# Layernorm, RNN and gated attention on one core: shifts spread through DRAM, more banks seeded by ScalarE, value sums on VectorE

## The chip, the cores and the metric

One NeuronCore of a Trainium2 chip runs the whole program. The metric is the time of one execution on the device in microseconds; the kernel before was run three times, 1688.15 to 1690.51 us, median 1690.17 us. The profile is of one further execution.

## The reference

The input x is 2 x 2048 x 256 in float32. A first half (layernorm, a tanh recurrence over 2048 steps, residual) is not touched by the change. The second half normalises the result and runs attention with gates:

```
q, k   = x @ Wq, x @ Wk                  # 8 heads of 64
wv     = top2_mask(x @ Ws) * sigmoid(x @ Ws)          # 8 heads x 5 experts
v      = einsum('bthe,btek->bhtk', wv, x @ Wv)        # value = weighed sum of 5 experts
probs  = softmax(q * scale @ k.T)        # 2048 x 2048 for each head
attn   = probs @ v
out    = einsum('bthe,bthk,ekd->btd', top2_mask(x @ Wd), attn, Wo);  x + out
```

So for each head the kernel needs the maximum of every row of scores (for a stable softmax), the scores again, their exponentials, the sums of these, and the product with v.

## The kernel before, in words

`attend` works on 8 pairs of heads (two heads fill the 128 partitions). A pair has 4 units, one for each chunk of 512 queries; a unit `u` has 16 steps, one for each tile of 128 keys. In all there are 32 units and 512 steps `g`; `j` is the step within its unit. Two steps make a block (named here by its even `j`: block 0, 2, ... 14). Every engine has its instructions written out in order, and semaphores tie them together.

In a block TensorE issues, in this order: the maxima products of one step (`maximum`, line 1015, into the single PSUM pair `mx_ps`), the transposed scores of both steps (`scores`, line 1054, into the pairs of banks `s_ps`), the second maxima product, the value products of the former block's two steps (`product`, line 1066), and then at most two other pieces of work, listed in `BESIDE`, in the banks which the first step's exponential has just left: a projection of q or k (line 997), the sums of a finished unit (1074), two transposes (1080, 1087), the spreading of the shifts (1023), in some units the output's transposes and products (1104, 1117).

The maxima are those of a later unit: `maxima_in` lets them run 16 + 4 steps ahead. VectorE reduces each to `tops` (line 898), and once a unit has all 16, to `shift`, the negated maximum of each query and head (line 903). The scores are computed with keys on partitions, so the shift must lie along the free axis, the same in every partition: `spread_shift` makes that with eight TensorE products against an identity, and ScalarE copies them to `shift_t` (`shift_over`, line 1212). A step's banks then get their shift in one of two ways. Where `seeded(g)` holds, ScalarE copies `shift_t` into the banks (`seed`, line 1205) and the scores accumulate on top. Otherwise TensorE writes it by a product with `pick` (`shifts`, line 1045). Even steps are seeded; an odd step is not when the block before had any beside work.

ScalarE in a block: it evacuates the former block's beside work (`keep` 1188, `keep_sums` 1218, `rows_over` 1230), computes the two exponentials (line 1199), then seeds the next block's steps. VectorE in a block: a maximum, the two additions of the probabilities' lower half (`add_low`, line 926), a maximum; in block 6 it first inverts the sums (932, 937). GpSimd adds the upper half (869), mixes the attention's output with its gates (843 to 854), and makes the values of the next pair, two tiles of keys at a time: two products with the gates (`values`, line 813) and three additions over the five experts (820, 826, 829). GpSimd has 8 such sets for a pair of heads, 64 in all; the first 8 come before the steps.

In the first half, lines 263 to 265 of VectorE compare router logits of experts `d` apart, in tensors whose innermost axis is the 5 experts. For `d` from 1 to 4 the innermost run has 4, 3, 2 and 1 elements, and the next run begins 5 elements later.

Of the kernel before, what the change touches and what calls it, by code (L numbers as in the profile page):

```python
# [489 lines left out]
LEAD = 20  # L490
# [14 lines left out]
def projection_in(g):  # L505

    p, s = divmod(g, PAIR)
    if p >= NP or s % UNIT not in (0, 6):
        return None
    what, q, n = (("k", p + 1, 0), ("k", p + 1, 1), ("q", p, 3), ("k", p + 1, 2),  # L510
                  ("k", p + 1, 3), ("q", p + 1, 0), ("q", p + 1, 1), ("q", p + 1, 2))[s // UNIT * 2 + (s % UNIT == 6)]
    return (what, q, n) if q < NP else None


def turned_in(g):

    u, j = divmod(g, UNIT)
    if UNIT + 1 <= u < UNIT + 9 and j in (8, 10):
        return 2 * (u - UNIT - 1) + (j == 10)
    if u in (NU - 2, NU - 1) and j in (0, 6, 10):  # L520
        return JT + 3 * (u - NU + 2) + (0, 6, 10).index(j)
    return None


def projected_in(g):
# [4 lines left out]
    return None  # L530

# [10 lines left out]
for _g in range(0, STEPS, BLOCK):  # L542
# [23 lines left out]
def seeded(g):  # L566

    n, second = divmod(g, BLOCK)
    return n > 0 and not (second and BESIDE[g - 1 - BLOCK])
# [11 lines left out]
def attend(nc, dram, wq, wk, wo, ident, gates, out):  # L581
    parked = nc.dram_tensor("acc_dram", [NCH, P, 4 * XV], F32, kind="Internal").ap()

    with ExitStack() as ctx:
# [19 lines left out]
        shift = sb("shift", [P, 2, 4, 2], F32R)  # L604
# [11 lines left out]
        mixed_v = sb("mixed_v", [P, 2, 2, E, DH])  # L616
# [17 lines left out]
        shift_ready, shift_turned, shift_in, seed_in = sem("shift_ready"), sem("shift_turned"), sem("shift_in"), sem("seed_in")  # L634
# [6 lines left out]
        xv_in, v_link, v_ready = [sem(f"xv_in{n}") for n in range(3)], sem("v_link"), sem("v_ready")  # L641
# [15 lines left out]

        def shift_banks(u):

            return s_pair[next(pair_of(g) for g in BESIDE if ("shift", u) in BESIDE[g])] if u else mx_ps  # L660
# [34 lines left out]
        with nc.Block() as block:  # L695

            @block.sync
            def _(sp):
# [11 lines left out]
                def load_values(t):  # L710
                    p, n = divmod(t, JT // 2)
                    if t >= 3:
                        sp.wait_ge(v_ready, t - 2)
# [15 lines left out]
                def store_rows(f):  # L729
# [3 lines left out]
                    for s2 in range(2):  # L733
                        sp.dma_start(rows[b, 2 * j + s2], y[f % 2][s2 * C:(s2 + 1) * C, :]).then_inc(out_in[f % 2], 16)

# [16 lines left out]
                for g in range(STEPS + 4):  # L752
# [9 lines left out]
                    if s == 18 and p + 2 < NP:  # L762
                        sp.wait_ge(projected, PROJECTIONS["q", p, 3] + 1)
                        load_weights(p + 2)
                    if j == 15 and UNIT - 3 <= u <= UNIT:
# [17 lines left out]
            def _(pool):  # L783
# [12 lines left out]
                v_links, o_links = [0], [0]  # L796
# [5 lines left out]
                def values(t, part):  # L802

                    p, n = divmod(t, JT // 2)
                    j0 = p // PAIRS * JT + 2 * n
                    m = mixed_v[:].rearrange("p j h e d -> p (j h) e d")
                    to = v_sb[p % 2][:, 2 * n:2 * n + 2].rearrange("p j h d -> p (j h) d")
                    if part == 0:
                        pool.wait_ge(xv_in[t % 3], 16 * (t // 3 + 1))
                        if t:  # L810
                            pool.wait_ge(v_ready, t)
                        for j in range(2):
                            linked(e.tensor_tensor(mixed_v[:, j],  # L813
                                                   xv_c[t % 3][:, j].unsqueeze(1).to_broadcast([P, 2, E, DH]),
                                                   gates[:, j0 + j, p % PAIRS * 2:p % PAIRS * 2 + 2, :]
                                                   .unsqueeze(3).to_broadcast([P, 2, E, DH]), ALU.mult),
                                   v_link, v_links)
                    elif part == 1:
                        pool.wait_ge(v_link, v_links[0])
                        linked(e.tensor_tensor(m[:, :, 0:4:2, :], m[:, :, 0:4:2, :], m[:, :, 1:4:2, :], ALU.add),  # L820
                               v_link, v_links)
                    elif part == 2:
                        pool.wait_ge(v_link, v_links[0])
                        if p >= 2:
                            pool.wait_ge(av_step, PAIR * (p - 1))
                        linked(e.tensor_tensor(to, m[:, :, 0, :], m[:, :, 2, :], ALU.add), v_link, v_links)
                    else:
                        pool.wait_ge(v_link, v_links[0])
                        e.tensor_tensor(to, to, m[:, :, 4, :], ALU.add).then_inc(v_ready, 1)
# [41 lines left out]
                for t in range(JT // 2):  # L871
                    for part in range(4):
                        values(t, part)
                for g in range(STEPS + BLOCK):
# [4 lines left out]
                    if g < STEPS and p < NP - 1:  # L879
                        t = (p + 1) * (JT // 2) + 2 * (s // UNIT)  # L880
                        if j < 4:
                            values(t, j)
                        elif j in (4, 5, 6, 13):
                            values(t + 1, (4, 5, 6, 13).index(j))
                    if 7 <= j <= 12 and u:
                        mix(u - 1, (j - 7) // 3, (j - 7) % 3)
# [5 lines left out]
            def _(eng):  # L892
                v = nc.vector

                def maximum(m):
# [3 lines left out]
                    if m % UNIT == UNIT - 1:  # L899
                        if u >= 2:  # L900
                            eng.wait_ge(shift_turned, u - 1)
                        eng.wait_ge(mx_free, m + 1)
                        v.tensor_reduce(shift[:, u % 2], tops[:, u % 2].rearrange("p i c h -> p i h c"), AX.X, ALU.max,
                                        negate=True).then_inc(shift_ready, 1)

                def add_low(g):
# [5 lines left out]
                    if j == 1:  # L912
                        if g == 1:
                            eng.wait_ge(shift_in, 1)
                        else:
# [10 lines left out]
                    v.tensor_tensor(to[:], x, former, ALU.add).then_inc(lo_added, 1)  # L926

# [19 lines left out]
                for m in range(UNIT):  # L947
                    maximum(m)
                for g in range(0, STEPS + BLOCK, BLOCK):
# [3 lines left out]
                    if j == 6 and u:  # L953
# [5 lines left out]
                    for m in maxima_in(g + 1) if g < STEPS else ():  # L959
                        maximum(m)  # L960
                inverse(NU - 1)
# [4 lines left out]
            def _(pe):  # L966
# [6 lines left out]
                def beside_read(what, of):  # L973
# [9 lines left out]
                    elif what == "shift":  # L983
                        pe.wait_ge(shift_in, of + 1)
# [16 lines left out]
                def maximum(m):  # L1001
                    u, i, c = m // UNIT, m % UNIT // NCH, m % NCH
                    p = u // NCH
                    if m == UNIT:
                        pe.wait_ge(shift_in, 1)
# [13 lines left out]
                def spread_shift(u, h):  # L1019

                    pe.wait_ge(shift_ready, u + 1)
                    for i in range(4):
                        ins = mm(shift_banks(u)[:, h, i * P:(i + 1) * P], shift[:, u % 2, i, h:h + 1].to_broadcast([P, P]),
                                 ident_r[:], start=True, stop=True)
                    if h:
                        ins.then_inc(shift_turned, 1)

                def shifts(g):
                    u, j = divmod(g, UNIT)
                    if j == 0:  # L1030
                        pe.wait_ge(shift_in, u + 1)
# [44 lines left out]

                def turn_sums(u):
                    pe.wait_ge(sums_kept, u + 1)
                    for i in range(4):
                        ins = nc.tensor.transpose(columns_bank(u)[:, i * P:(i + 1) * P], sums_t[:, i * P:(i + 1) * P],  # L1080
                                                  ident[:])
                    ins.then_inc(sums_turned, 1)
# [219 lines left out]
```

## Time and profile before

| | |
|---|---|
| median of 3 runs | 1690.17 us |
| profiled execution, its own time | 1687.83 us |
| span of its trace | 1686.0 us |
| busy, share of the span | PE 94%, GpSimd 77%, ScalarE 65%, VectorE 65% |
| mean granted clock of TensorE | 0.979 of full |

The span runs from the first instruction to the last; some 2 us lie around it. The first scores of the steps start 275.5 us into the span, the last ones at 1648.8 us. Engines are busy only where an instruction of theirs runs; PE's busy time is modelled and overlaps waits shorter than its pipeline.

### The profile page before, as it was taken

Reading aid. Unit: us, or ns where it says so; the run is one execution under the profiler, and the core shown is the slowest. Engines: PE = TensorE matmul, PEld = TensorE weight load, DVE = VectorE, ACT = ScalarE, POOL = GpSimd, SP = SyncE. Lnnn points to the kernel's source line nnn. Section 1 sums busy time; section 2 is a strip of 40 time slices with the busy share of each in tenths; the row PEclk is TensorE's granted clock in tenths of the full one; section 3 lists DMA queues with packets and bytes.
Section 4 is the critical chain, followed back from the end, with each engine's and each line's share of the span. In section 5 each row is a group of like instructions: output and inputs, shape, how many; then the busy total and the mean of one; then the engine's idle time right before and its main releaser. Section 6 shows DMA issues by size and latency. Waiting matters only on the chain. (4 is left out here: it accounts for less than half of the span.)

```text
span 1686.0 us, 24531 instructions
## 1 busy us (share of the span) xinstructions
PE 1591.4 (94%) x8203; PEld 696.2 (41%) x8203; DVE 1088.7 (65%) x1530; ACT 1091.4 (65%) x1397; POOL 1297.8 (77%) x1090
## 2 busy tenths in 40 slices
PE   6977746999999999999999999999999999999997
PEld 5974412333333333333333334444444443333443
DVE  7118845766767777766777666666666667777731
ACT  3323313777777777777777776666666667787773
POOL 1006349698889999999999988888888889977774
PEclk9988877999999999999999999999999999999999
DMA  3004542111111111111111121111211211000002
GB/s 122 0 2 122 174 140 87 48 41 41 41 48 41 41 42 47 41 41 41 48 57 57 57 77 58 32 61 59 67 57 55 62 40 41 30 1 1 13 17 66
DMA packets 64120, 89.29 MB, mean 53 GB/s; under 512 B 5312, under 2 KB 45312, under 8 KB 63488
## 3 DMA queue, kind: packets, MB, share of 16 engines
q1 hardware_dynamic: 64000, 87.79, 16.6%
q8 instruction: 63, 1.03, 0.2%
q14 instruction: 57, 0.47, 0.1%
HBM read 67.32 MB, written 20.45 MB: 52 GB/s over the span
## 5 line engine op out<-in xcount | busy, mean ns | idle before, releaser
L898 DVE TENSOR_REDUCE tops<-mx_ps 128x2 f32<-128x1024 f32 x512 | 625.4, 1222 | 356.5 <-PE mx_ps L1015 355.8
L869 POOL TENSOR_TENSOR sum_hi<-sum_hi,probs 128x512 f32<-128x512 f32 x448 | 570.4, 1273 | 101.6 <-ACT probs L1199 88.8
L1199 ACT ACTIVATE probs<-s_ps 128x1024 f32<-128x1024 f32 x512 | 518.1, 1024 | 184.5 <-PE s_ps L1054 114.1
L1054 PE MATMUL s_ps<-q_s,k_s 64*128 64x512 f32 x2048 | 519.8, 597 | 0.4 <-ACT s_ps L1205 0.4
L1066 PE MATMUL av<-probs,v_sb 128*64 128x512 f32 x2048 | 495.8, 605 | 0.0
L1015 PE MATMUL mx_ps<-k_hi,q_hi 64*128 64x512 f32 x1024 | 323.0, 627 | 21.2 <-DVE tops L898 20.0
L1205 ACT ACTIVATE s_ps<-shift_t 128x1024 f32<-128x1024 f32 x327 | 330.2, 1024 | 8.1
L926 DVE TENSOR_TENSOR sum_ps<-probs,sum_ps 128x512 f32<-128x512 f32 x416 | 287.2, 690 | 27.1 <-ACT probs L1199 7.6
L1066 PEld LDWEIGHTS av<-probs,v_sb 128*64 128x64 f32 x2048 | 124.2, 136 | 281.3 <-issue 183.5
L1054 PEld LDWEIGHTS s_ps<-q_s,k_s 64*128 64x128 f32 x2048 | 183.8, 186 | 89.7 <-ACT s_ps L1205 46.3
L813 POOL TENSOR_TENSOR mixed_v<-xv_c,gates 128x640 f32<-128x640 f32 x128 | 158.4, 1259 | 65.1 <-DMA xv_c<-xv_dram 63.9
L1015 PEld LDWEIGHTS mx_ps<-k_hi,q_hi 64*128 64x128 f32 x1024 | 96.7, 185 | 243.2 <-DVE tops L898 152.8
L843 POOL TENSOR_TENSOR mixed_o<-o_rows,chosen 128x640 f32<-128x640 f32 x128 | 158.5, 1259 | 9.0 <-ACT o_rows L1230 8.6
L199 POOL TENSOR_SCALAR xn<-x_sb,sm 128x256 f32<-128x256 f32 x32 | 42.0, 1326 | 145.0 <-DVEq L290 145.0
L1045 PE MATMUL s_ps<-shift_t,pick 64*128 64x512 f32 x370 | 121.2, 651 | 0.1
L997 PE MATMUL s_ps<-xc,w_pair 128*64 128x512 f32 x480 | 114.8, 599 | 0.0
L820 POOL TENSOR_TENSOR mixed_v<-mixed_v 128x512 f32<-128x512 f32 x64 | 81.5, 1273 | 0.7
L854 POOL TENSOR_TENSOR acc<-acc,mixed_o 128x640 f32<-128x640 f32 x48 | 74.3, 1548 | 0.2
L849 POOL TENSOR_TENSOR acc<-acc,mixed_o 128x640 f32<-128x640 f32 x48 | 74.0, 1543 | 0.2
L1045 PEld LDWEIGHTS s_ps<-shift_t,pick 64*128 64x128 f32 x370 | 35.3, 186 | 85.6 <-ACT q_s L1188 21.0
L435 ACT ACTIVATE h_t<-z,bias 128x128 f32 (+1 forms) x96 | 30.1, 364 | 57.6 <-PE z L330 56.5
L997 PEld LDWEIGHTS s_ps<-xc,w_pair 128*64 128x64 f32 x480 | 34.5, 138 | 69.0 <-issue 64.1
(120 smaller groups left out, 1286.8 us busy)
## 6 DMA issues: line engine op xcount, KB each, us to landing
xc<-x2t_dram SPq DMA_DIRECT2D x60, 512.0 KB, 4.2
xv_c<-xv_dram SPq DMA_DIRECT2D x64, 320.0 KB, 4.3
xv_dram<-tok_sb SPq DMA_DIRECT2D x32, 160.0 KB, 1.8
x_sb<-x SPq DMA_DIRECT2D x4, 1024.0 KB, 7.5
x_dram<-x_sb SPq DMA_DIRECT2D x8, 512.0 KB, 5.3
x2t_dram<-xn_t SPq DMA_DIRECT2D x8, 512.0 KB, 3.3
x<-x_dram SPq DMA_DIRECT2D x32, 128.0 KB, 3.6
out<-y SPq DMA_DIRECT2D x64, 64.0 KB, 2.0
```

The costliest lines, as they stand in the source:

```text
L813: linked(e.tensor_tensor(mixed_v[:, j], xv_c[t % 3][:, j].unsqueeze(1).to_broadcast([P, 2, E, DH]), gates[:, j0 + j, p % PAIRS * 2:p % PAI ...
L843: linked(e.tensor_tensor(mixed_o[:, j], o_rows[:, 2 * batch + j].unsqueeze(2).to_broadcast([P, 2, E, DH]), chosen[:, 2 * batch + j].unsque ...
L869: e.tensor_tensor(a, a0, x, ALU.add).then_inc(hi_added, 1)
L898: v.tensor_reduce(tops[:, u % 2, i, c, :], mx_ps[:], AX.X, ALU.max).then_inc(mx_free, 1)
L926: v.tensor_tensor(to[:], x, former, ALU.add).then_inc(lo_added, 1)
L997: ins = mm(bank_of(key)[half, :], w_pair[p % 2][:, k, 0 if what == "k" else 1, half], tokens[:, k, :], start=(k == 0), stop=(k == DC - 1))
L1015: ins = mm(mx_ps[:, h, :], q_hi[u % SLOTS][HALVES[h], i * P:(i + 1) * P], k_hi[p % 2][HALVES[h], c * CH:(c + 1) * CH], start=True, stop=True)
L1045: mm(s_ps[2 * pair_of(g) + h], pick[HALVES[h], :], shift_t[u % 2][HALVES[h], h, :], start=True, stop=False)
L1054: mm(s_ps[2 * pair_of(g) + h], k_s[p % 2][HALVES[h], j * P:(j + 1) * P], q_s[u % SLOTS][HALVES[h], :], start=False, stop=True, skip_group_ ...
L1066: ins = mm(av[HALVES[h], :], v_sb[p % 2][:, j, h, :], probs[g % PBUF][:, h, :], start=(j == 0), stop=(j == UNIT - 1))
L1199: a(probs[g % PBUF][:], s_pair[pair_of(g)][:], ACT.Exp, scale=SCALE).then_inc(exp_done, 2)
L1205: a(s_pair[pair_of(g)][:], shift_t[g // UNIT % 2][:].bitcast(F32), ACT.Copy).then_inc(seed_in, 1)
```

## The change

There are five edits. (1) `spread_shift` moves to SyncE's queue, at j = 8 of the unit before: a DMA writes `shift` element by element to a row in DRAM, a second one reads that row into all 128 partitions of `shift_t`. Only the first unit's shifts still go through TensorE. The beside work "shift" and `shift_over` are gone, and the maxima run up to 8 steps ahead instead of 4. (2) An odd step is unseeded only if the block before had "turned" or "projected" beside it; `seed` then waits for what reads the banks. (3) Beside work stands between the two value products. ScalarE evacuates it in the same block, after the first seed and ahead of the second; the sums move from block 2 to 4, the transposes from 4 to 6, the second projection from 6 to 2. (4) GpSimd only weighs the values; `mixed_v` is doubled, and VectorE sums the five experts in one reduction (`add_values`), at the end of block 4 for one set and of block 12 for the other. (5) GpSimd's mixing begins at j = 9 instead of 7.

```diff
+def lead(g):
+    return (min(g, 8) + 1) // 2 + min(max(g - 8, 0) // 8, 4)
 def maxima_in(g):
-    lo, hi = ((g * 3 + 1) // 2 if g < 8 else g + 4 for g in (g, g + 1))
+    lo, hi = (x + lead(x) for x in (g, g + 1))
 def projection_in(g):
-    if p >= NP or s % UNIT not in (0, 6):
+    if p >= NP or s % UNIT not in (0, 2):
+def values_added_in(g):
+    u, j = divmod(g, UNIT)
+    if g < 2 * (JT // 2 - 2):
+        return [g // 2 + 2]
+    if j == (4 if u else 12) and u < NU - NCH:
+        return [(u // NCH + 1) * (JT // 2) + 2 * (u % NCH)]
+    if u and j == 12 and u < NU - NCH:
+        return [(u // NCH + 1) * (JT // 2) + 2 * (u % NCH) + 1]
+    return [JT // 2 + 1] if g == UNIT else []
...
-    if _u and _j == 2:
+    if _u and _j == 4:
         _what.append(("sums", _u - 1))
-    if _u and _j == 4:
+    if _u and _j == 6:
         _what += [("columns", _u - 1), ("rows", _u - 1)]
-    if _j == 12 and _u < NU - 1:
-        _what += [("shift", _u + 1)] * 2
...
 def seeded(g):
-    return n > 0 and not (second and BESIDE[g - 1 - BLOCK])
+    return n > 0 and not (second and any(what in ("turned", "projected") for what, _ in BESIDE[g - 1 - BLOCK]))
...
+                def spread_shift(u):
+                    sp.wait_ge(shift_ready, u + 1)
+                    sp.dma_start(shift_row[u % 2].rearrange("(a q) -> q a", q=P), shift[:, u % 2].rearrange("p h i -> p (h i)").bitcast(F32),
+                                 allow_slow_non_contiguous=True).then_inc(shift_out, 16)
+                    sp.wait_ge(shift_out, 16 * u)
...
+                    sp.dma_start(shift_t[u % 2][:].rearrange("p h q -> p (h q)").bitcast(F32), shift_row[u % 2].partition_broadcast(P)
+                                 ).then_inc(shift_in, 16)
...
+                def add_values(t):
+                    p, n = divmod(t, JT // 2)
+                    eng.wait_ge(v_mixed, 2 * (t + 1))
+                    if p >= 2:
+                        eng.wait_ge(av_step, PAIR * (p - 1))
+                    v.tensor_reduce(v_sb[p % 2][:, 2 * n:2 * n + 2].rearrange("p j h d -> p (j h) d"),
+                                    mixed_v[t % 2][:].rearrange("p j h e d -> p (j h) d e"), AX.X, ALU.add
+                                    ).then_inc(v_ready, 1)
...
                     if g:
                         product(g - 2)
-                        product(g - 1)
                     for n, (what, of) in enumerate(BESIDE[g]):
...
+                    if g:
+                        product(g - 1)
...
-                for g in range(0, STEPS + BLOCK, BLOCK):
+                for g in range(0, STEPS, BLOCK):
                     u, j = divmod(g, UNIT)
                     if u and j == 2:
                         outputs_over(u - 1)
-                    for what, of in dict.fromkeys(BESIDE[g - BLOCK]) if g else ():
+                    for step in (g, g + 1):
+                        exponential(step)
+                    if g + BLOCK < STEPS:
+                        seed(g + BLOCK)
+                    for what, of in BESIDE[g]:
...
+                    if g + BLOCK < STEPS and seeded(g + BLOCK + 1):
+                        seed(g + BLOCK + 1)
```

## Rows read from the trace of the kernel before

**Rows 1.** The page: engine, busy us (share), instructions.

```profile
PE   1591.4 (94%) x8203; PEld 696.2 (41%) x8203; DVE 1088.7 (65%) x1530; ACT 1091.4 (65%) x1397; POOL 1297.8 (77%) x1090
```

**Rows 2.** Busy times by window, one unit: PE, PEld, DVE, ACT, POOL, clock, DMA, GB/s.

```profile
700.00:742.00 42.00, 42.00 (x208) 16.00 (x206) 30.04 (x35) 31.97 (x35) 41.24 (x35) 1.00 0.13 42
```

**Rows 3.** TensorE's timeline (start, length, line): first maxima of blocks, from 700.69 one unit.

```profile
700.69 0.50 PE L1015 MATMUL mx_ps<-k_hi,q_hi 64*128 64x512 f32 x2
...
706.75 0.50 PE L1015 MATMUL mx_ps<-k_hi,q_hi 64*128 64x512 f32 x2
...
712.25 0.50 PE L1015 MATMUL mx_ps<-k_hi,q_hi 64*128 64x512 f32 x2
...
738.29 0.50 PE L1015 MATMUL mx_ps<-k_hi,q_hi 64*128 64x512 f32 x2
...
739.47 0.50 PE L1045 MATMUL s_ps<-shift_t,pick 64*128 64x512 f32 x2
739.81 1.02 PE L1054 MATMUL s_ps<-q_s,k_s 64*128 64x512 f32 x4
...
742.86 0.50 PE L1015 MATMUL mx_ps<-k_hi,q_hi 64*128 64x512 f32 x2
```

**Rows 4.** Timeline: shift spreading; a projection and the first of its two copies.

```profile
737.25 1.11 PE L1023 MATMUL s_ps<-ident_r,shift 128*128 128x128 f32 x8
...
722.12 1.89 PE L997 MATMUL s_ps<-xc,w_pair 128*64 128x512 f32 x8
...
724.05 0.60 ACT L1188 ACTIVATE q_hi<-s_ps 128x512 fp32r<-128x512 f32 x1 [1.66 <-PE s_ps L997]
```

**Rows 5.** Timeline of a block with neither beside work nor shift products.

```profile
728.57 0.50 PE L1015 MATMUL mx_ps<-k_hi,q_hi 64*128 64x512 f32 x2
...
728.91 1.97 PE L1054 MATMUL s_ps<-q_s,k_s 64*128 64x512 f32 x8
...
729.12 1.23 DVE L898 TENSOR_REDUCE tops<-mx_ps 128x2 f32<-128x1024 f32 x1 [0.88 <-PE mx_ps L1015]
...
730.06 1.97 ACT L1199 ACTIVATE probs<-s_ps 128x1024 f32<-128x1024 f32 x2 [0.36 <-issue]
730.26 1.49 DVE L926 TENSOR_TENSOR sum_ps<-probs,sum_ps 128x512 f32<-128x512 f32 x2
...
731.05 1.94 PE L1066 MATMUL av<-probs,v_sb 128*64 128x512 f32 x8
...
731.65 1.22 DVE L898 TENSOR_REDUCE tops<-mx_ps 128x2 f32<-128x1024 f32 x1
...
732.06 1.97 ACT L1205 ACTIVATE s_ps<-shift_t 128x1024 f32<-128x1024 f32 x2
...
732.92 0.19 PEld L1015 LDWEIGHTS mx_ps<-k_hi,q_hi 64*128 64x128 f32 x2 [0.82 <-DVE tops L898]
```

**Rows 6.** VectorE's groups by line and form, first 300 us: count, busy, mean ns.

```profile
L898 DVE TENSOR_REDUCE tops<-mx_ps 128x2 f32<-128x1024 f32 x28 | 34.3, 1224 | 40.4 <-PE mx_ps L1015 40.4
...
L242 DVE TENSOR_REDUCE worst<-diff 128x1 f32<-128x252 f32 x1 | 0.4, 416 | 0.0
```

**Rows 7.** VectorE's timeline in the router stage.

```profile
201.97 0.40 DVE L264 TENSOR_TENSOR rank<-rank,above 128x128 f32<-128x128 f32 x1
...
217.84 0.29 DVE L264 TENSOR_TENSOR rank<-rank,above 128x128 f32<-128x128 f32 x1
```

**Rows 8.** VectorE's timeline in the first unit of steps.

```profile
288.87 1.23 DVE L898 TENSOR_REDUCE tops<-mx_ps 128x2 f32<-128x1024 f32 x1 [1.07 <-PE mx_ps L1015]
```

**Rows 9.** GpSimd's groups from 300 us on: the largest addition of a value set.

```profile
L820 POOL TENSOR_TENSOR mixed_v<-mixed_v 128x512 f32<-128x512 f32 x54 | 68.8, 1274 | 0.0
```

**Rows 10.** DMA issues: tile, count, KB each, median us to landing.

```profile
xc<-x2t_dram SPq DMA_DIRECT2D x60, 512.0 KB, 4.2
xv_c<-xv_dram SPq DMA_DIRECT2D x64, 320.0 KB, 4.3
...
bias<-bi SPq DMA_DIRECT2D x1, 1.0 KB, 5.0
```

More of the change, by code:

```diff
@@ L489 @@
 CONSTS = 7
-LEAD = 20
 PBUF = 6
@@ L615, in attend @@
         xv_c = [sb(f"xv_c{n}", [P, 2, E, DH]) for n in range(3)]
-        mixed_v = sb("mixed_v", [P, 2, 2, E, DH])
+        mixed_v = [sb(f"mixed_v{n}", [P, 2, 2, E, DH]) for n in range(2)]
         mixed_o = sb("mixed_o", [P, 2, 2, E, DH])
@@ L764, in _ @@
                         load_weights(p + 2)
+                    if j == 8 and u < NU - 1:
+                        spread_shift(u + 1)
                     if j == 15 and UNIT - 3 <= u <= UNIT:
@@ L871, in _ @@
                 for t in range(JT // 2):
-                    for part in range(4):
-                        values(t, part)
+                    for j in range(2):
+                        weigh_values(t, j)
                 for g in range(STEPS + BLOCK):
@@ L880, in _ @@
                         t = (p + 1) * (JT // 2) + 2 * (s // UNIT)
[L881 to L886, printed above, removed]
+                        first = (0, 4) if u else (8, 12)
+                        for n in range(2):
+                            if j - first[n] in (0, 1):
+                                weigh_values(t + n, j - first[n])
+                    if 9 <= j <= 14 and u:
+                        mix(u - 1, (j - 9) // 3, (j - 9) % 3)
                 for batch in range(2):
@@ L948, in _ @@
                     maximum(m)
+                for t in range(2):
+                    add_values(t)
                 for g in range(0, STEPS + BLOCK, BLOCK):
@@ L960, in _ @@
                         maximum(m)
+                    for t in values_added_in(g):
+                        add_values(t)
                 inverse(NU - 1)
@@ L1137, in _ @@
                 pe.wait_ge(mx_free, UNIT)
-                for h in range(2):
-                    spread_shift(0, h)
+                spread_first_shift()
                 for g in range(0, STEPS, BLOCK):
@@ L1161, in _ @@
                             turn_rows(of)
-                        elif what == "shift":
-                            spread_shift(of, n)
                         elif what == "turned":
@@ L1254, in _ @@
                             rows_over(of)
-                        elif what == "shift":
-                            shift_over(of)
                         elif what == "turned":
                             turned_over(of)
-                    for step in range(g, min(g + BLOCK, STEPS)):
-                        exponential(step)
-                    for step in (g + BLOCK, g + BLOCK + 1):
-                        if step < STEPS and seeded(step):
-                            seed(step)
+                    if g + BLOCK < STEPS and seeded(g + BLOCK + 1):
+                        seed(g + BLOCK + 1)
                 outputs_over(NU - 1)
```

138 lines of the change are left out of this document (67 added, 71 removed).

## The prediction, made before the change was run

> **What bounds the kernel now.** I read the page's busy shares first, then busy times by window, then the timeline of one unit. TensorE is busy 94% of the span [rows 1] and without a gap in the steps: 42.00 of 42 us in one unit, against 31.97 on ScalarE, 30.04 on VectorE and 41.24 on GpSimd [rows 2]. That is modelled time, so I look at what each block waits for. A unit lasts 742.86 - 700.69 = 42.17 us [rows 3]. A block with no beside work and no shift product lasts 732.93 - 728.57 = 4.36, and its end is set by VectorE: the weight load of the next maximum waited for `tops` [rows 5]. The loop there is: product to reduction 0.55, reduction 1.23, two additions, reduction 1.22 ending at 732.87, next product 0.05 later. TensorE alone would need 4.25: in the block 738.29 to 742.86 (4.57) one shift product takes 739.81 - 739.47 = 0.34 [rows 3], and 4.57 - 0.34 = 4.23. ScalarE is as close. Its exponentials and seeds fill 730.06 to 734.03, and they form a ring with TensorE: the second step's scores (the later half of those at 728.91, from about 729.77 to 730.88), the second exponential to 732.03, two seeds to 734.03, and 0.09 later the second scores of the next block: 4.3 us [rows 5]. So three engines are within 0.1 us of each other in a plain block, and only blocks with beside work leave VectorE and ScalarE slack.
>
> **The change, part by part.**
>
> *What TensorE sheds.* Unseeded steps fall from 185 to 35, so 150 shift pairs go, at 0.34: 51 us. The 31 spreadings take 738.29 - 737.25 = 1.04 each [rows 3, 4]: 32 us. The rest of its work is the same, in another order. Per unit that is 5 x 0.34 + 1.04 = 2.7, which leaves 42.17 - 2.7 = 39.4. If TensorE were the only limit the steps would lose some 75 to 83 us.
>
> *ScalarE.* It gets 5 seeds more a unit (0.99 each) and one copy of 1.02 fewer: 31.97 + 3.9 = 35.9 of about 42, so it fits on average, but not in a projection's block. Count from the start of the second scores (729.77): the second exponential is done at 2.26 and a seed at 3.31. TensorE starts the value products at 1.28 [rows 5] and after one of them, 0.9, the projection at 2.18; with 1.89 [rows 4] it ends at 4.07. The two copies, 0.60 each and a tenth overlapped [rows 4], run from 4.12 to 5.20. The seed of the odd step 5.24 to 6.25, its scores at 6.33. TensorE alone would be there at 706.75 - 700.69 = 6.06, the length of a block with a projection now [rows 3]. So each of two projection blocks costs 0.27 more than its products: +0.5 a unit. For sums (one copy of 0.60) and transposes the same count gives 5.06 and 5.15, just under TensorE's 5.2 and 5.27: nothing. `outputs_over` in block 2 delays the exponentials by 0.3, while the projection of that block is still running: nothing. The earlier place of beside work costs no wait, as the first exponential is done 1.31 after the second scores begin and the work starts at 2.18.
>
> *VectorE's value sums.* 56 of the 64 sets fall into the steps of 28 units, two a unit. What one costs is the open number. A reduction of 1024 elements takes 1224 ns, one of 252 takes 416 [rows 6]: 1.05 ns each and 0.15 fixed, so 1280 elements take at least 1.49. But `add_values` reads its five experts 64 floats apart, each element alone. The router stage has the nearest rows: 128 elements take 0.29 where the innermost run has four, and 0.40 where it is a single element five floats from the next [rows 7]. That is 0.11 / 128 = 0.86 ns more an element, so 1280 x 1.91 + 0.15 = 2.6 us. Ends: 1.49 and 2.6 (the singles there are also written apart, which `add_values` does not do, hence the lower end). I take 2.6, since reading singles is what both share.
> The Trainium skill speaks against this edit too: "SBUF — State Buffer", Door 1: The DMA port swizzle, says that SBUF has 16-byte lines and that each access that crosses to a new line pays a penalty. By that rule, the rows' 0.86 ns is what every read here pays; without it the sum would be rival A below.
>
> *Where it lies.* In block 12 the set comes between the second reduction and the next block's first, where only 0.55 us are free (the product's latency, rows 5). Block 14 has to wait 2.6 + 0.05 - 0.55 = 2.1 us, and nothing behind it makes up for it, because in a plain block the chain maximum, reduction, additions, reduction is already the bound. In block 4 the sums' products give VectorE 0.9 of slack (712.25 - 706.75 = 5.50, less 0.34 for the shift and 4.25, rows 3), so of the same 2.1 some 1.1 reaches TensorE in block 6. GpSimd loses three additions a set, the largest 1.27 [rows 9], some 2.8 in all; it is not the bound and the gain is nothing, but it then has room for the later DMA of a unit's second set, which now queues behind block 2's projection and lands 4.3 later [rows 10]: a wait of some 6 us with 6 buffers of probabilities as cover, cost nothing.
>
> *The shift's DMAs.* Ready at the end of block 6, needed by the seed issued in block 14: 17 us. The reading one is like `xc` (512 KB, 4.2). The writing one has 1024 elements of 4 bytes; nearest row `bias`, 256 of them in 5.0 [rows 10]. Bounds 2 to 20; I take 5, by that row, since its 5.0 came while larger loads ran. Sum 9, hidden with 8 to spare. For the first unit, whose maxima end in block 10, the 17 are 8 and up to 2 may show once. SyncE's later issues wait behind them without harm: its next load is due a block after.
>
> **Sum.** A unit: 39.4, and 0.5 for ScalarE, 2.1 and 1.1 for the value sums, and 0.4 as four blocks more run at VectorE's 4.35 instead of 4.25: 43.5 against 42.17, or +1.4; there are 19 such (1 to 16, 25 to 27): +27. Eight units with output work (17 to 24) lose 2.7 of products, and are given 0.5 + 0.1 + 1.1 and 1.8 (block 14 has a bit of cover): +0.8 each, +6. The last four units have no value sets: -5. Unit 0 is bound by VectorE, with 7 sets now in it: four in blocks where 1.07 are free [rows 8], 1.5 each, three at 2.1; less 2 of products: +10. Four maxima more in plain blocks of units 0 to 2, at 1.8, less what the last blocks save: +4. Total +42. The profiled execution took 1687.8 (span 1686.0), which gives 1730; it lies 2.4 below the median, so the time is 1732.
>
> **Rivals.** *A: the sums run at the contiguous rate (1.49).* Then block 14 waits 1.0 and block 6 nothing much: a unit -0.7, an output unit -1.0, unit 0 +3, together 19 x -0.7 - 8 - 5 + 3 + 4 = -19: 1671, faster. The sign turns at about 1.8 us for a set. For it: one long reduction writes few elements and has a single input. Against: rows 7. *B: TensorE alone stays the bound*, the waits on ScalarE and VectorE being covered by queues: -75 and a few us for unit 0: 1617. Against it stands the wait in rows 5, which is there already. *C: the scattered DMA takes over 13 us*, so ScalarE's first seed of each unit waits: at 20 us (256 elements in 5.0, four times over) 31 x 7 = +217, near 1950 on top of the forecast; from 13 us on it shows. *D: a set costs something in between*, about 1.8 us: 1690.
> The Trainium skill, "DMA: Bandwidth & Descriptors", Rules for kernel authors, says that a strided last dimension becomes one descriptor per element; that is rival C's mechanism, and no row of this trace has 1024 of them.
>
> **Chances.** The forecast 0.52 (1712 to 1752, as ScalarE's 0.5 a unit and block 6's 1.1 may fail either way), A 0.27 (1655 to 1688), B 0.08, C 0.05, D 0.08. No change is within 0.2%, 3.4 us, which is about what the measurement can tell. The range 1655 to 1760 leaves out B, C and the tails.  Faster 0.36, same 0.05, slower 0.59.
>
> **What would show it.** Right: a mean of 2.4 to 2.8 us for the new reduction, TensorE's maxima of block 14 and block 6 waiting for `tops`, units of 43 to 44 us, blocks with a projection at 6.3, seeds that never wait for `shift_t` after the first unit. Wrong: a reduction of 1.5 us (rival A), units under 40.5 us (B), ScalarE idle for the DMA at the head of each unit (C).

## The result, and the profile after

The changed kernel takes 1745.22 us (median; 1743.93 to 1748.87), the kernel before 1690.34 in the same rounds: ratio 1.0331, 95% interval 1.0313 to 1.0349. It is slower, as forecast (1732), and inside the range, but the 13 us between forecast and result hide larger misses of both signs. One execution of kernel e8 below, of ten, took 3171.62 us, lies in a slow state and enters no ratio.

Page of the kernel after, part 1, lines of part 5 (count | busy, mean ns | idle before, releaser) and of part 6 (KB each, us to landing):

```profile
PE 1568.4 (90%) x7655; PEld 640.4 (37%) x7655; DVE 1232.3 (71%) x1594; ACT 1190.5 (68%) x1516; POOL 1132.2 (65%) x898
...
L906 DVE TENSOR_REDUCE tops<-mx_ps 128x2 f32<-128x1024 f32 x512 | 625.0, 1221 | 304.5 <-PE mx_ps L1035 304.2
...
L1243 ACT ACTIVATE s_ps<-shift_t 128x1024 f32<-128x1024 f32 x477 | 481.9, 1024 | 28.2 <-DMA shift_t<-shift_dram 7.2
...
L835 POOL TENSOR_TENSOR mixed_v<-xv_c,gates 128x640 f32<-128x640 f32 x128 | 160.8, 1260 | 267.7 <-DMA xv_c<-xv_dram 191.7
...
L942 DVE TENSOR_REDUCE v_sb<-mixed_v 128x256 f32<-128x1280 f32 x64 | 154.5, 2415 | 0.0
...
xc<-x2t_dram SPq DMA_DIRECT2D x60, 512.0 KB, 4.1
xv_c<-xv_dram SPq DMA_DIRECT2D x64, 320.0 KB, 4.3
shift_t<-shift_dram SPq DMA_DIRECT2D x31, 512.0 KB, 4.5
```

The work went where the diff sends it. Against [rows 1] TensorE lost 23 us of busy time and still stands 4 points lower in share: the span grew by 55.9 (1686.0 to 1741.9) while nobody was busier than VectorE's 71%. The new reduction takes 2.42 us, near the 2.6 forecast.

One unit in steady state, busy times by window (PE, PEld, DVE, ACT, POOL, clock, DMA, GB/s), to be set beside [rows 2]:

```profile
700.00:742.00 42.00, 40.21 (x188) 13.87 (x184) 33.53 (x36) 34.76 (x40) 33.51 (x27) 1.00 0.22 60
```

TensorE now has holes (40.21 of 42), where before it had none. TensorE's timeline over one unit, from the last block of the unit before: the scores L1076 that open each block, and what opens a gap:

```profile
746.53 1.91 PE L1076 MATMUL s_ps<-q_s,k_s 64*128 64x512 f32 x8
749.67 0.50 PE L1035 MATMUL mx_ps<-k_hi,q_hi 64*128 64x512 f32 x2 [1.22 <-DVE tops L906]
...
752.53 1.88 PE L1076 MATMUL s_ps<-q_s,k_s 64*128 64x512 f32 x8
...
758.49 2.30 PE L1076 MATMUL s_ps<-q_s,k_s 64*128 64x512 f32 x8
...
764.87 2.30 PE L1076 MATMUL s_ps<-q_s,k_s 64*128 64x512 f32 x8
...
770.39 1.88 PE L1076 MATMUL s_ps<-q_s,k_s 64*128 64x512 f32 x8
...
776.19 1.88 PE L1076 MATMUL s_ps<-q_s,k_s 64*128 64x512 f32 x8
...
780.64 1.89 PE L1076 MATMUL s_ps<-q_s,k_s 64*128 64x512 f32 x8
...
785.00 1.92 PE L1076 MATMUL s_ps<-q_s,k_s 64*128 64x512 f32 x8
...
789.35 1.92 PE L1076 MATMUL s_ps<-q_s,k_s 64*128 64x512 f32 x8
```

The blocks last 5.96 and 6.38 (a projection in each), 5.52, 5.80, 4.45, 4.36, 4.35 and, the last, some 6.0. The last has no beside work; its gap of 1.22 comes from VectorE, whose timeline there shows the set between two maxima:

```profile
744.91 1.22 DVE L906 TENSOR_REDUCE tops<-mx_ps 128x2 f32<-128x1024 f32 x1
746.05 2.43 DVE L942 TENSOR_REDUCE v_sb<-mixed_v 128x256 f32<-128x1280 f32 x1
748.38 1.23 DVE L906 TENSOR_REDUCE tops<-mx_ps 128x2 f32<-128x1024 f32 x1
```

Now the steps unit by unit, from the weight load of step 0's scores to that of the next unit's step 0, in us, from one profiled execution each. The first scores stand at 275.5 before and 275.4 after.

```
unit             0     1     2     3-16  17-24  28    29    30
before           45.9  42.2  42.2  42.2  46.2   38.1  40.3  43.1
after            81.1  50.0  46.8  42.7  46.6   36.8  38.7  41.3
difference      +35.2  +7.8  +4.6  +0.5  +0.4   -1.3  -1.6  -1.8
```

Units 25 to 27 go as 3 to 16, so the 17 of them give some +10, the eight output units +3, the last ones -5. **85% of the loss, 47.6 of 55.9 us, lies in the first three units.** What happens there (timeline of all engines in unit 0, kernel after):

```profile
290.76 1.97 PE L1017 MATMUL s_ps<-xc,w_pair 128*64 128x512 f32 x4 [10.78 <-DMA xc<-x2t_dram]
...
304.39 2.48 POOL L835 TENSOR_TENSOR mixed_v<-xv_c,gates 128x640 f32<-128x640 f32 x2 [18.30 <-DVE v_sb L942]
...
312.68 2.47 POOL L835 TENSOR_TENSOR mixed_v<-xv_c,gates 128x640 f32<-128x640 f32 x2 [5.82 <-DVE v_sb L942]
...
321.46 2.47 POOL L835 TENSOR_TENSOR mixed_v<-xv_c,gates 128x640 f32<-128x640 f32 x2 [6.31 <-DVE v_sb L942]
323.89 1.26 POOL L877 TENSOR_TENSOR sum_hi<-probs 128x512 f32<-128x512 f32 x1
325.27 1.94 ACT L1221 ACTIVATE probs<-s_ps 128x1024 f32<-128x1024 f32 x2 [13.84 <-POOL sum_hi L877]
```

GpSimd's program has the pair's eight sets ahead of its first `sum_hi`. From the third set on, the weighing needs a buffer that VectorE's sum of two sets earlier frees, and VectorE makes that sum only at its place among the steps, one a block in unit 0. So GpSimd reaches `sum_hi` at 323.89; by then the six buffers of probabilities are full and ScalarE has waited 13.84 us. SyncE's value loads wait for the same chain, and the tokens of the next projection stand behind them in its queue (the 10.78). The same timeline's windows, of which these are three:

```profile
285.00:295.00 10.00, 4.24 (x10) 1.13 (x10) 0.00 (x0) 0.52 (x2) 1.09 (x1) 0.50 0.57 190
...
315.00:325.00 10.00, 5.11 (x20) 1.64 (x16) 6.69 (x6) 0.00 (x0) 3.69 (x4) 0.84 0.14 34
325.00:335.00 10.00, 6.68 (x18) 2.19 (x18) 3.82 (x4) 7.67 (x8) 6.47 (x6) 0.54 0.00 0
```

TensorE is busy under half of the stretch 285 to 295 and about half of 315 to 325, and its granted clock is low around each stall: 0.50, the 1.2 GHz level, throughout the first stretch, 0.54 in the one behind the second.

### The profile page after: what moved, and what is told of

It is laid out like the page before. It is cut to its first block and busy times, and to the rows that moved or that the text cites. A ratio compares the mean times of both kernels' runs of the same rounds, so it can differ in the third digit from the quotient of the medians.

```text
span 1741.9 us, 23636 instructions
## 1 busy us (share of the span) xinstructions
PE 1568.4 (90%) x7655; PEld 640.4 (37%) x7655; DVE 1232.3 (71%) x1594; ACT 1190.5 (68%) x1516; POOL 1132.2 (65%) x898
## 2 busy tenths in 40 slices
DMA packets 100821, 105.62 MB, mean 61 GB/s; under 512 B 38048, under 2 KB 78048, under 8 KB 100192
## 3 DMA queue, kind: packets, MB, share of 16 engines
q1 hardware_dynamic: 100704, 104.18, 19.8%
## 5 line engine op out<-in xcount | busy, mean ns | idle before, releaser
L1221 ACT ACTIVATE probs<-s_ps 128x1024 f32<-128x1024 f32 x512 | 503.4, 1022 | 219.7 <-issue 111.7
L1076 PE MATMUL s_ps<-q_s,k_s 64*128 64x512 f32 x2048 | 514.0, 606 | 17.6 <-ACT s_ps L1243 11.7
L1088 PE MATMUL av<-probs,v_sb 128*64 128x512 f32 x2048 | 528.7, 612 | 0.0
L1243 ACT ACTIVATE s_ps<-shift_t 128x1024 f32<-128x1024 f32 x477 | 481.9, 1024 | 28.2 <-DMA shift_t<-shift_dram 7.2
L1035 PE MATMUL mx_ps<-k_hi,q_hi 64*128 64x512 f32 x1024 | 301.4, 585 | 72.0 <-DVE tops L906 67.3
L1076 PEld LDWEIGHTS s_ps<-q_s,k_s 64*128 64x128 f32 x2048 | 181.9, 188 | 184.4 <-ACT s_ps L1243 146.3
L1088 PEld LDWEIGHTS av<-probs,v_sb 128*64 128x64 f32 x2048 | 120.2, 136 | 233.7 <-issue 183.6
L942 DVE TENSOR_REDUCE v_sb<-mixed_v 128x256 f32<-128x1280 f32 x64 | 154.5, 2415 | 0.0
L877 POOL TENSOR_TENSOR sum_hi<-probs 128x512 f32<-128x512 f32 x32 | 42.7, 1335 | 22.0 <-ACT probs L1221 21.7
L319 PE MATMUL z<-xn_t,wi_sb 128*128 (+1 forms) x384 | 50.7, 275 | 1.7 <-DVE xn_t L221 0.9
```

What stands on the lines that cost most here:

```text
L877: e.tensor_tensor(a, a0, x, ALU.add).then_inc(hi_added, 1)
L942: v.tensor_reduce(v_sb[p % 2][:, 2 * n:2 * n + 2].rearrange("p j h d -> p (j h) d"), mixed_v[t % 2][:].rearrange("p j h e d -> p (j h) d e ...
L1035: ins = mm(mx_ps[:, h, :], q_hi[u % SLOTS][HALVES[h], i * P:(i + 1) * P], k_hi[p % 2][HALVES[h], c * CH:(c + 1) * CH], start=True, stop=True)
L1076: mm(s_ps[2 * pair_of(g) + h], k_s[p % 2][HALVES[h], j * P:(j + 1) * P], q_s[u % SLOTS][HALVES[h], :], start=False, stop=True, skip_group_ ...
L1088: ins = mm(av[HALVES[h], :], v_sb[p % 2][:, j, h, :], probs[g % PBUF][:, h, :], start=(j == 0), stop=(j == UNIT - 1))
L1221: a(probs[g % PBUF][:], s_pair[pair_of(g)][:], ACT.Exp, scale=SCALE).then_inc(exp_done, 2)
```

## The experiments

Two questions at first: is the price of a set its stride or its place, and is unit 0's loss VectorE's load or the ring between the queues of GpSimd, VectorE and SyncE? Later ones ask what edits 1 to 3 are worth without edit 4. The diffs are shortened. All ratios are to the kernel before, with 95% intervals.

**e1: sums of as many elements, read in memory order.** Each adds five neighbours, which are not the five experts, so the sum over the experts is left out.

```diff
-  mixed_v[t % 2][:].rearrange("p j h e d -> p (j h) d e"), AX.X, ALU.add
+  mixed_v[t % 2][:].rearrange("p j h e d -> p (j h e d)")
+      .rearrange("p (a d e) -> p a d e", a=4, e=E), AX.X, ALU.add
```

> One edit to the changed kernel: the value sum adds five neighbouring elements instead of five that lie 64 floats apart; count of elements and place in the order stay, the values it makes are not the reference's. If the stride is what made a set take 2.42 us, it now takes 1.49 (from the reductions of 1024 and 252 elements, 1224 and 416 ns). Then a steady unit of 42.7 us loses most of the 1.6 it waits in block 14 and the 0.5 in block 6: 0.9 + 0.5, 41.2 to 41.4, and the whole some 27 x 1.4 + 7 x 0.9 = 45 us: about 1700. Rival: the reduction costs 2.4 by its number of elements or its 256 results, wherever they lie: the time stays at 1745.

Measured 1701.63 (1.0062, 1.0040 to 1.0084). VectorE's group of that line:

```profile
L942 DVE TENSOR_REDUCE v_sb<-mixed_v 128x256 f32<-128x1280 f32 x64 | 94.4, 1476 | 0.0
```

1476 ns against 2415 for the same 1280 elements: the stride of 64 floats costs 0.94 us, or 0.73 ns an element; the contiguous figure is what [rows 6] gave (1.49). A steady unit falls from 42.7 to 41.4, block 14 from 6.0 to 4.97. Unit 0 falls only from 81.1 to 76.5: cheaper sets help little there.

**e2: GpSimd sums the first pair's eight sets itself**, before the steps, by the three additions of the kernel before; VectorE sums the other 56.

```diff
+  def sum_values(t):   # three additions, v_link between them
     for t in range(JT // 2):
         for j in range(2):
             weigh_values(t, j)
+        sum_values(t)
...
-    if g < 2 * (JT // 2 - 2):
-        return [g // 2 + 2]
...
-                for t in range(2):
-                    add_values(t)
```

> The first pair's 8 value sets are summed by GpSimd ahead of the steps, as in the kernel before; all later ones by VectorE. My theory for unit 0 (81.1 us against 45.9): GpSimd has the first 8 sets ahead of its first probability sum, each needs VectorE's sum of two sets before, VectorE does one a block, so the exponential of step 6 waits for GpSimd until 325 us; and SyncE's loads of tokens stand behind the loads of values, so the first projection waits 10.8 us. Then unit 0 falls to 47 to 50 us, and the whole to about 1745 - 32 = 1713. Rival: unit 0 is slow because VectorE has 7 sets more in blocks that it bounds (some 2 us each, 10 to 12 in all) and the extra maxima and the clock do the rest: then unit 0 stays over 65 us and the whole over 1730.

Measured 1714.28 (1.0136, 1.0119 to 1.0153), so 31 us less than the changed kernel. Unit 0 takes 50.6 instead of 81.1, and the rest is unchanged (49.7, 46.9, 42.7). VectorE's load alone, 6 sets at 2.42, is at most 14.5 us of these 30.5; the ring is the rest, 16 or more.

In this profile the first scores come 5.1 us later (280.5), but not by the edit. In e6 below, where GpSimd also sums these sets first, they stand at 276.3, and in e7, whose program ahead of the steps is the changed kernel's, at 281.5. The first half simply differs by some 5 us between executions; from 120 to 160 us its granted clock is 0.80 in the changed kernel's profile and 0.73 in that of e7. So units are compared by profiles, and whole kernels by medians.

**e3: the same sets at another place**: in blocks 0 and 2 of the next unit, which hold projections.

```diff
-  if j == (4 if u else 12) and u < NU - NCH: ...
-  if u and j == 12 and u < NU - NCH: ...
...
+  if 0 < u <= NU - NCH and j in (0, 2):
+      return [JT // 2 + 2 * (u - 1) + j // 2]
```

> The value sums of a unit move from blocks 4 and 12 to blocks 0 and 2 of the next unit, which have a projection beside them and last 6.0 and 6.4 us against VectorE's 4.35. If the 2.42 us of a set cost only where they find no slack, block 14 falls from 5.93 to 4.57, block 6 from 5.77 to 5.3, blocks 0 and 2 grow by less than 0.3 each, and a steady unit lasts 40.8 to 41.2 instead of 42.7: the whole 1745 - 26 x 1.7 = about 1701. Rival: VectorE's 33.5 us a unit and the ring between the engines carry any added work through wherever it stands: the unit stays within 0.4 of 42.7 and the whole above 1735.

Measured 1696.04 (1.0029, 1.0019 to 1.0039). The set has not become cheaper, but nobody waits for it (VectorE's group, then its timeline in a projection's block, kernel e3):

```profile
L940 DVE TENSOR_REDUCE v_sb<-mixed_v 128x256 f32<-128x1280 f32 x64 | 154.1, 2410 | 0.0
```

```profile
742.40 1.23 DVE L904 TENSOR_REDUCE tops<-mx_ps 128x2 f32<-128x1024 f32 x1 [0.35 <-PE mx_ps L1033]
743.55 2.43 DVE L940 TENSOR_REDUCE v_sb<-mixed_v 128x256 f32<-128x1280 f32 x1
746.42 1.22 DVE L904 TENSOR_REDUCE tops<-mx_ps 128x2 f32<-128x1024 f32 x1 [0.45 <-PE mx_ps L1033]
```

After the set VectorE still idles 0.45 us for TensorE's maximum. A steady unit is 40.7, 2.0 less; block 14 is 4.35, block 6 5.42 (from 5.80), blocks 0 and 2 as they were. So the sets' price in the changed kernel was 1.6 in block 14 and 0.4 in block 6.

**e6: edit 4 undone**: GpSimd weighs and sums, as before; edits 1, 2, 3 and 5 stay.

```diff
-  weigh_values(t, j)                # GpSimd
-  add_values(t)                     # VectorE, one reduction
+  values(t, part)                   # GpSimd: weighing and three additions
```

> Edit 4 undone alone: GpSimd weighs and sums all the values as before, everything else as changed. This measures what edits 1 to 3 bring. By the products they take from TensorE, a unit would be 42.17 - 2.7 + 0.5 (ScalarE in projection blocks) + 0.4 = 40.4; but GpSimd had 41.24 busy of 42 us a unit before. If GpSimd is then the bound a unit lasts 41 to 41.5 and the whole is about 1690 - 31 x 0.9 = 1662; if its waits shrink and it isn't, 40.4 and 1640. Rival: the edits 1 to 3 are themselves worth nothing or cost (late DMAs of the shifts, beside work earlier): 1685 or more.

Measured 1668.76 (0.9874, 0.9856 to 0.9892). Edit 4 alone is thus 76 us of loss, by the profiles 31 in unit 0 and 45 in units 3 to 30, and the other edits are a gain of 1.3%. Either theory had put it at 1662 or lower; the missing part is in units 0 to 2, as e4 and e9 show. Its window:

```profile
700.00:742.00 42.00, 41.66 (x198) 14.65 (x196) 31.21 (x37) 36.72 (x41) 41.44 (x34) 1.00 0.20 64
```

GpSimd's 41.44 of 42 does not bind in a steady unit: it lasts 40.7, as in e3.

**e4: e2 and e3 together.**

> The edits of e2_gpsimd_first_sets and e3_sets_in_projection_blocks together. If the two losses are separate (unit 0's chain, the sets' place), they add: 1696 - 31 = 1665, units 40.7, unit 0 about 50. It would then equal e6_gpsimd_sums_all (1668.8) within 5 us: VectorE's sums would cost nothing more in the right blocks than GpSimd's. Rival: part of unit 0's loss is only the sets' place, so the sum counts something twice and the time stays over 1675.

Measured 1669.57 (0.9880, 0.9858 to 0.9901), the same as e6: once they harm nowhere, VectorE's sums are worth nothing either. What is left above 40.7 stands in units 0 to 2: 50.8, 49.6, 44.7. Block 6 of units 1 and 2, with a third maximum but no set and no wait for a DMA, lasts 9.40 there and 5.42 in later units, so 4.0 each.

**e5: e4 with the four extra maxima in the projections' blocks.** The lead grows from 4 to 8 steps by a third maximum in four of the blocks; here these are blocks 0 and 2 of units 1 and 2, instead of 6 and 14.

```diff
-  return (min(g, 8) + 1) // 2 + min(max(g - 8, 0) // 8, 4)
+  return (min(g, 8) + 1) // 2 + sum(g > x for x in
+         (UNIT + 1, UNIT + 3, 2 * UNIT + 1, 2 * UNIT + 3))
```

> As e4_both, and the four extra maxima which build the longer lead stand in blocks 0 and 2 of units 1 and 2 instead of blocks 6 and 14 of units 0 to 2. In e6_gpsimd_sums_all units 1 and 2 take 50.0 and 44.7 us against 40.7 for the next ones. If these 13 us come from third maxima in blocks without slack (two reductions one after the other with TensorE waiting), both fall to 42 to 43 and the whole to 1655 to 1660. Rival: they come from the wait for the shift's DMAs (3 to 6.6 us of ScalarE at the head of units 1 and 2) and from the clock: then unit 1 stays over 46 and the whole moves less than 4 us.

Measured 1671.02 (0.9888, 0.9865 to 0.9911): a miss. In unit 2 the two blocks last 9.36 and 10.07 where those of later units last 5.93 and 6.38, so 3.4 and 3.7 more. The first of them begins at a low clock already (0.72 from 378 to 384), behind a wait of 2.65 us for a seed, so the second is the cleaner price. Timelines of TensorE and VectorE and windows there, block 2 of unit 2, kernel e5:

```profile
387.67 0.50 PE L1043 MATMUL mx_ps<-k_hi,q_hi 64*128 64x512 f32 x2
...
392.10 0.70 PE L1043 MATMUL mx_ps<-k_hi,q_hi 64*128 64x512 f32 x2 [1.56 <-DVE tops L916]
392.73 1.97 PE L1096 MATMUL av<-probs,v_sb 128*64 128x512 f32 x4
394.50 2.46 PE L1025 MATMUL s_ps<-xc,w_pair 128*64 128x512 f32 x8
```

```profile
389.35 1.57 DVE L944 TENSOR_TENSOR sum_ps<-probs 128x512 f32<-128x512 f32 x1
390.84 1.21 DVE L916 TENSOR_REDUCE tops<-mx_ps 128x2 f32<-128x1024 f32 x1
```

```profile
384.00:390.00 6.00, 5.85 (x30) 2.04 (x28) 5.32 (x4) 3.28 (x6) 2.12 (x2) 1.00 0.24 81
390.00:396.00 6.00, 4.43 (x16) 1.26 (x14) 5.21 (x4) 2.49 (x3) 4.53 (x4) 0.72 0.02 8
```

TensorE idles 1.56 us for `tops`: the third product needs the banks of the second, whose reduction stands behind the additions on VectorE. The granted clock is 0.72 over the window with that gap: four value products take 1.97 where they take 1.08 at full clock, the projection 2.46 where it takes 1.89. Against the same block of a later unit, the value products start 2.3 us later, the maximum's own price, and what follows takes 1.4 more, the clock's. That a block has slack on average did not save it, as the wait comes all at once.

**e7: the odd step after a projection unseeded**, so that TensorE adds the shifts and ScalarE is spared a seed in these blocks; the rest as in the changed kernel.

```diff
-  any(what in ("turned", "projected") for what, _ in BESIDE[g - 1 - BLOCK])
+  any(what in ("turned", "projected", "projection") for what, _ in BESIDE[g - 1 - BLOCK])
```

> The changed kernel, but the odd step after a projection is unseeded again (57 steps: a shift product of 0.34 us on TensorE instead of a seed of 1.0 us on ScalarE behind the projection's copies). My step says that ScalarE's chain makes block 2 last 6.38 us where TensorE needs 6.06: the shift product adds 0.34 to TensorE and takes ScalarE's chain away, so block 2 is 6.35 to 6.45 and the whole within 4 us of 1745. Rival: ScalarE isn't the bound there, and TensorE gets 0.34 longer 57 times: 1764. Other rival: ScalarE's chain reaches into other blocks too, and the time falls by over 8 us.

Measured 1739.36 (1.0295, 1.0273 to 1.0317). Block 2 falls from 6.38 to 6.19, block 4 from 5.52 to 5.33, and block 6 rises from 5.79 to 5.96, because what comes earlier meets the value set: -0.2 a unit net, and 5.9 us in all where I had expected at most 4. ScalarE's chain does set the projection's block.

**e8: e4 with edit 1 undone**: TensorE spreads the shifts again, lead of 4 steps.

```diff
-  if j == 8 and u < NU - 1: spread_shift(u + 1)      # SyncE
+  if _j == 12 and _u < NU - 1: _what += [("shift", _u + 1)] * 2
...
-  return (min(g, 8) + 1) // 2 + min(max(g - 8, 0) // 8, 4)
+  return (min(g, 8) + 1) // 2
```

> As e4_both, with edit 1 undone: the shifts are spread by TensorE and copied by ScalarE in block 12, the step after is unseeded, and the maxima run 4 steps ahead. A unit gains 1.04 for the spreading, 0.34 for the shift product: 40.7 becomes 42.0 to 42.2, +42 over 31 units; units 0 to 2 lose the extra maxima and the waits for the DMAs, -15. So about 1665 + 27 = 1692, and the DMAs through DRAM are worth some 27 us net. Rival: block 12's spreading was hidden behind VectorE's 4.35, so that a unit gains under 0.8 and the time is below 1675: then the way through DRAM brings nothing.

Measured 1689.63 (1.0000, 0.9989 to 1.0011). A steady unit is 42.0, unit 0 45.4, no tail in units 1 and 2. So edits 2, 3 and 5 together, with the sets well placed, are worth 0.2 a unit (edit 5 was not tried alone); edit 1 is worth 1.3 (42.0 against 40.7), 37.5 us over units 3 to 30, and pays for it in units 0 to 2 with 15.6 (50.8 + 49.6 + 44.7 against 45.4 + 42.0 + 42.0): 22 us by the profiles, 20 by the medians.

**e9: e4 with the extra maxima before and at step 0**: the lead is 8 steps at once.

```diff
-  return (min(g, 8) + 1) // 2 + min(max(g - 8, 0) // 8, 4)
+  return (min(g, 8) + 1) // 2 + 4 * (g > 0)
```

> The kernel with both sets moves of e4_both (GpSimd sums the first pair's eight sets; the other sets stand in the blocks with projections), 1669.6 us, and the four extra maxima taken right before and at step 0, so that the lead is eight units of steps from there on and no unit has a third maximum. Theory: the third maxima and the late shift DMA are what lengthens units 1 and 2 (49.6 and 44.7 us against 40.7) and the DMA wait at the end of unit 0 is another 4 us or so; the four maxima taken early cost one plain maximum each, four times the 2.1 us of VectorE's part, as nothing lies beside them: 1669.6 - 9 - 4 - 5 + 8 = about 1660, range 1652 to 1665. Rival: the growth of units 1 and 2 belongs to the first projections and the start of the second pair, not to the third maxima: then they stay near 49 and 45 and the time is 1670 or more.

Measured 1656.89 (0.9801, 0.9781 to 0.9821). Units 0, 1 and 2 fall to 43.5, 41.0 and 40.8 (-7.3, -8.6, -3.9: 19.8 us). The medians fall by 12.7, as the four maxima ahead of the steps have to be paid there: they follow each other at 2.1 us, 8.5 in all. (The first scores come only 4.3 us later than in e4's profile, which has one of the longer first halves.) ScalarE waits nowhere for the shift's DMA; in e4 that was 9.6 us (waits of ScalarE, kernel e4):

```profile
ACT s_ps L1251 <- DMA shift_t<-shift_dram: 9.6, 2, 6.7
```

**e10: e9 with e7's edit.**

> The kernel of e9_lead_at_start, with the odd step after each plain projection not seeded by ScalarE but added to by TensorE (the edit of e7). Theory: the projection block is set by ScalarE's chain, which the unseeding shortens by 0.2 us a unit as in e7, so 5 us below e9: about 1655. Rival: with the sets now in these same blocks VectorE shares the work there and TensorE's added pair counts in full: same as e9 within 2 us, or up to 5 us slower.

Measured 1646.76 (0.9735, 0.9715 to 0.9756), the best of all, 2.6% under the kernel before and 5.6% under the changed one. A steady unit is 40.3: now that no set stands in block 6, both 0.2 of e7 stay, and the gain of 10 us on e9 is twice what I had expected. In this profile TensorE has no gap left in the unit, as it had none in [rows 2]:

```profile
700.00:742.00 42.00, 41.97 (x204) 15.25 (x202) 35.84 (x38) 34.61 (x38) 36.25 (x28) 1.00 0.19 54
```

**e11: e6 with e9's edit**: GpSimd sums, lead at the start.

> The kernel of e6_gpsimd_sums_all (GpSimd sums the weighed experts again, 1668.8 us) with the four extra maxima taken right before and at step 0. Theory: VectorE's summing is worth nothing once the maxima are spread through DRAM, since in e6 and e4 the steady units are equal (40.7 us): within 3 us of e9_lead_at_start, about 1660. Rival: with the maxima ahead GpSimd's longer sets become the last thing waited for in unit 0: 5 to 10 us above e9.

Measured 1656.91 (0.9794, 0.9773 to 0.9814), e9's time to the tenth; unit 0 takes 43.3. It is a balance: unit 17 is 1.5 us longer than in e9 and unit 28, which has e9's last two sets, 2.5 shorter. Edit 4 gains nothing in the best surroundings found.

## Why the prediction was right, and where it was wrong

*Sign and the steady unit.* The unit rose by 0.5 to 42.7, not by 1.4 to the 43 to 44 that were to show the forecast right. Three terms:

- The set was priced 2.6 and takes 2.42; the rule worked out from [rows 7], 0.86 ns for each single read, is 0.73 here. The Trainium skill's "SBUF — State Buffer", Door 1, on a penalty for each access that crosses to a new 16-byte line, fits: e1 changes only the order of reading and gives back 0.94 us. Rival A, whose price e1 brings about, would have been wrong with its 1671 too: e1 takes 1701.63, since unit 0 is still 76.5.
- Block 14 waits 1.6 where 2.1 was said, block 6 0.4 where it was 1.1 (e3). Both steps are right in place and mechanism and too large. 0.2 in each is the set's price; the rest of block 6 is its slack, larger than the 0.9 I gave it. Of block 14's remaining 0.3, the rows of VectorE's timeline in the result show two tenths: the set begins before the reduction ahead of it ends (746.05 against 744.91 + 1.22), and the next one before the set ends (748.38 against 746.05 + 2.43).
- The two projection blocks, 6.33 from second scores to second scores, were measured at 6.38 each, and e7 confirms that ScalarE's chain sets them. Without sets the prediction's unit would be 43.5 - 3.2 = 40.3, and e3 and e6 show 40.7.

*"It is not the bound and the gain is nothing", of GpSimd.* The step that failed most. Its gain is nothing (e11), but unit 0 was counted as VectorE's load, +10, and came out at +35.2. I asked how long VectorE is busy with the sets and not who waits in order behind them. Edit 4 turned eight sets that depended only on loads and on GpSimd itself into ones of which six wait for a VectorE sum, four of these for a sum placed among the steps, in front of GpSimd's first `sum_hi` and of SyncE's token loads. The rule to name what is queued behind a new wait was followed for steady units, where the second set's wait of some 6 us has cover, and not for the first unit, where GpSimd has eight sets in a row. e2 shows it: 30.5 us gone from the unit, and 31 from the median. The 4.7 by which unit 0 still exceeds the 45.9 of before stand in block 14 (10.9 us), which has a third maximum, a set and the late shifts.

*Shift DMAs.* The writing one was put at 5 by the nearest row, `bias`, and lands after 9.4; with 4.5 for the reading one the two last 14, not 9. The DMA issues of the kernel after, as the trace lists them (KB each, median us):

```profile
shift_dram<-shift SPq DMA_DIRECT2D x31, 4.0 KB, 9.4
```

Hidden in steady units as forecast (17 us of cover), but at the heads of units 1 and 2 ScalarE waits 4.2 and 3.0 where "up to 2, once" was said. Unit 2 had not been counted: in unit 1 the lead is still 6 steps, so its maxima end in block 8, and ScalarE asks for the shifts 12 us later. It was nearer rival C's 13 us than I had it. That this cost nothing is luck: TensorE has no gap for a seed at these two heads, only gaps for `tops` (2.0 and 1.2 us in each block 14), and these hide the DMA. In e4, whose block 14 has no set, TensorE idles 2.65 and 0.31 us for the seeds there. The packets under 512 B rise from 5312 to 38048, some 1056 a unit, as the Trainium skill's "DMA: Bandwidth & Descriptors", Rules for kernel authors, lets one expect of a strided last dimension.

*Four extra maxima.* Priced 1.8 each less what the last blocks save, +4. Units 1 and 2 alone, with three of the four, grew by 12.4, of which 1.0 is the steady rise. Block by block, against the same block of later units, block 6 of unit 1 is 2.4 longer, its block 14 3.9 and block 6 of unit 2 4.1, 10.4 for three; the last 1.1 stand in blocks 0 and 4 of unit 1. The term left out is the clock. In the kernel after, TensorE idles the same 2.02 us for the third maximum in block 6 of unit 1 and of unit 2; behind it the clock holds in unit 1 (1.00 in the window 370 to 400) and falls in unit 2 (0.93 in the window 400 to 450). TensorE's timeline, unit 1, then unit 2:

```profile
380.00 0.50 PE L1035 MATMUL mx_ps<-k_hi,q_hi 64*128 64x512 f32 x2 [2.02 <-DVE tops L906]
380.42 1.08 PE L1088 MATMUL av<-probs,v_sb 128*64 128x512 f32 x4
381.43 0.66 PE L1102 MATMUL s_ps<-ident,sums_t 128*128 128x128 f32 x4
```

```profile
429.07 0.50 PE L1035 MATMUL mx_ps<-k_hi,q_hi 64*128 64x512 f32 x2 [2.02 <-DVE tops L906]
429.50 1.80 PE L1088 MATMUL av<-probs,v_sb 128*64 128x512 f32 x4
431.23 1.12 PE L1102 MATMUL s_ps<-ident,sums_t 128*128 128x128 f32 x4
```

The transposes take 1.12 where they take 0.66 in unit 1. So a third maximum costs 2.4 us at full clock, not far from the 1.8 forecast, and 4.0 where the clock falls (e4 too). Why it falls behind one of two equal gaps, the runs do not show. No run removes the third maxima alone, so these prices are read from blocks of one kernel; e9 removes them together with the late shifts.

*Output units and the end.* +0.4 instead of +0.8; the last units -5, as said.

In sum: +42 was 27 + 6 - 5 + 10 + 4; measured are some 10 + 3 - 5 + 35 + 12 = 55 for a span that grew by 55.9 (the 12 holds units 1 and 2 whole, which the 27 had for 3). The forecast had 17 us too many in the steady and output units (30 against 13) and 31 too few in the first three (17 against 48). The sign and the two waits for `tops` are earned; that the total came within 13 us is partly luck, as the two misses have opposite signs.

## What to carry to other kernels

When work moves from one engine to another, follow the first pass through the pipeline apart from the steady one: where the giving engine runs ahead, each handed-over sum turns its head start into a wait, with its whole in-order queue behind it. Put an operation that does not fit in the shortest block of a ring where a long product hides it (2.41 us cost nothing beside a projection and 1.6 us in a plain block), and build up a lead before the ring starts, not inside it. And a transfer that moves single elements needs a row of its own kind before its price is believed.

## What the runs showed of the hardware

Unexpected was how much the price of a short gap of TensorE varies: the same idle time of 2.02 us for one reduction made a block 2.4 us longer where the granted clock stayed at 1.00, and 4.1 where it fell (units 1 and 2 of the changed kernel); in e5 a gap of 1.56 us lies in a window of 6 us with a granted clock of 0.72, and the block is 3.7 longer. The first half of the program, the same in all kernels, took some 5 us more in some executions than in others. The Trainium2's VectorE reads 1280 fp32 elements in 1.48 us in memory order and in 2.42 at steps of 64 floats. A DMA of 1024 elements of 4 bytes from SBUF to DRAM lands after 9.4 us, 512 KB read back into all partitions after 4.5.
